# Cross attention four units behind self attention, and one normalisation for a half of both

**Profiler page.** How to read it: one execution, slowest core, us unless ns; L and a number is a source line. 1 busy time by engine, 2 the same in 40 slices (tenths; PEclk the granted TensorE clock), 3 DMA queues, 4 the chain that set the end, 5 groups by cost and what they waited for, 6 DMA issues and landing times. The chain is left out here.

```text
span 1831.1 us, 51868 instructions
## 1 busy us (share of the span) xinstructions
PE 1580.2 (86%) x20148; PEld 1223.0 (67%) x20148; DVE 1607.5 (88%) x2767; ACT 1194.9 (65%) x2041; POOL 917.6 (50%) x891
## 2 busy tenths in 40 slices
PE   0179999999999999999999999985899999686899
PEld 0157888888888888888888888863344344332788
DVE  5658999999999999999999999974699699799887
ACT  0046778787777777777777777764565699543332
POOL 5025877787787777878778777874000000000000
PEclk9789999999999999999999999986899999898899
DMA  3034443434344343444444434321347537462465
GB/s 100 12 98 114 128 123 109 133 113 122 109 128 127 106 134 116 118 118 122 131 111 128 122 110 121 103 84 51 142 177 302 214 135 265 180 219 79 166 228 180
DMA packets 226025, 246.20 MB, mean 134 GB/s; under 512 B 51696, under 2 KB 184064, under 8 KB 225792
## 3 DMA queue, kind: packets, MB, share of 16 engines
q1 hardware_dynamic: 225792, 243.02, 42.0%
HBM read 137.11 MB, written 99.35 MB: 129 GB/s over the span
## 5 line engine op out<-in xcount | busy, mean ns | idle before, releaser
L1012 POOL TENSOR_TENSOR self_p_lo<-self_p,self_p_hi 128x512 f16<-128x512 f32 x256 | 297.1, 1161 | 112.0 <-ACT self_p L738 111.8
L998 POOL TENSOR_TENSOR cross_u<-cross_y,cross_mx 128x480 f32<-128x480 f32 x256 | 252.9, 988 | 136.0 <-DVE cross_mx L865 135.0
L1012 POOL TENSOR_TENSOR cross_p_lo<-cross_p,cross_p_hi 120x512 f16<-120x512 f32 x256 | 297.1, 1161 | 6.0 <-ACT cross_p L738 6.0
L1135 PE MATMUL banks<-x_hl,w_gu_t 128*128 128x512 f16 x528 | 204.1, 387 | 46.2 <-PEq L1197 15.3
L1065 POOL PARTITION_ALL_REDUCE stats<-stats x5 | 1.8, 357 | 416.3 <-DVE stats L1058 403.1
L736 ACT ACTIVATE self_p_hi<-banks 128x512 f16<-128x512 f32 x256 | 152.3, 595 | 84.6 <-PE banks L606 84.5
L1136 PE MATMUL banks<-x_hl,w_gu_t 128*128 128x512 f16 x528 | 204.4, 387 | 0.0
L1137 PE MATMUL banks<-x_hl,w_gu_t 128*128 128x512 f16 x528 | 204.0, 386 | 0.0
L736 ACT ACTIVATE cross_p_hi<-banks,shift 120x512 f16<-120x512 f32 x256 | 179.2, 700 | 15.2 <-PE banks L606 14.7
L851 DVE SCALAR_TENSOR_TENSOR self_u<-banks,self_mx 128x512 f32<-128x512 f32 x256 | 177.0, 691 | 8.8
L846 DVE TENSOR_REDUCE self_mx<-banks 128x4 f32<-128x512 f32 x256 | 174.3, 681 | 10.1 <-PE banks L572 9.5
(11 more groups left out here) (212 smaller groups left out, 5239.3 us busy)
## 6 DMA issues: line engine op xcount, KB each, us to landing
q_stack<-q_scratch SPq DMA_DIRECT2D x192, 128.0 KB, 2.7
q_scratch<-q_t SPq DMA_DIRECT2D x64, 256.0 KB, 2.7
x_scratch<-x SPq DMA_DIRECT2D x64, 256.0 KB, 2.1
x_hl<-x_parts_scratch SPq DMA_DIRECT2D x28, 512.0 KB, 5.0
k_blk<-k_scratch SPq DMA_DIRECT2D x192, 64.0 KB, 2.7
raw_gate_scratch<-stage SPq DMA_DIRECT2D x16, 768.0 KB, 3.3
slot_in<-raw_gate_scratch SPq DMA_DIRECT2D x16, 768.0 KB, 4.2
up_scratch<-f_up SPq DMA_DIRECT2D x12, 768.0 KB, 4.1
```

The costliest lines, as they stand in the source:

```text
L998: pool.tensor_tensor(C.u[:, r, :].rearrange("p (h n) -> p h n", h=HU), C.y[:, r, :].rearrange("p (h n) -> p h n", h=HU), C.mx[:, r, :].uns ...
L1012: pool.tensor_tensor(att_.p_lo[0:n, kk % 4, :], att_.p32[0:n, kk % 2, :], att_.p_hi[0:n, kk % 4, :], ALU.subtract).then_inc(att_.s_lo, 1)
L1135: pe.matmul(bank, w_gu_t[:, k, 0, cols], hi, start=k == 0, stop=False)
```

**Old kernel.**

- median of three runs: 1829.22 us (1828.81 to 1834.48)
- profiled execution: 1832.92 us, span 1831.1 us
- busy VectorE / TensorE / ScalarE / GpSimd: 88% / 86% / 65% / 50% of the span
- last maximum of h (end of the attention part): at 1276.81 us
- `normalise`, reciprocal, window 200 to 1200 us: 114 of 248 ns
- `normalise`, product, the same window: 114 of 425 ns
- reading x1 back and adding the projection (L939): 692 ns each

**Task.**

```python
x = x + self_attn(layernorm(x))           # causal, window of 64
x = x + cross_attn(ctx, ctx, layernorm(x), mask)
x = x + ffn(layernorm(x))                 # 4-bit weights, 16-bit activations, maxima over all of x

# in both attentions, per head
logits = q @ k.T / sqrt(16)               # masked
out = softmax(logits) @ v                 # heads side by side, then out @ Wo + bo
```

**Patch.** Cross attention lags self attention by 4 units and no longer by 2, so that both finish a half of the tokens in the same unit (2 and 6). Their weighted values lie in adjacent PSUM banks, and one reciprocal and one product now normalise a half of each. In the first passes and the last ones the call covers just the attention that is running. The jobs are dealt out anew: D1 and D2 (transposes and output projection of cross attention) go to units 0 and 1 of the next pass, D3 (transposes of h) to unit 5, X1 and X2 (context) to units 3 and 7. The DMAs of x1, x2, h, the context and k2 move with them in SyncE's order; x1 is reloaded in the middle of a pass.

```diff
-CROSS_LAG = 2
+CROSS_LAG = 4
-JOBS = [["P1", "X1"], ["P3"], ["P2"], ["D3", "B1"], ["X2", "B2"], ["D1"], ["P4", "B3"], ["B4", "D2"]]
+JOBS = [["P1", "D1"], ["P3", "D2"], ["P2"], ["B1", "X1"], ["B2"], ["D3"], ["P4", "B3"], ["B4", "X2"]]
-         "X1": MID, "X2": MID, "D1": END, "D2": END, "D3": LAST}
+         "X1": MID, "X2": MID, "D1": LAST, "D2": LAST, "D3": LAST}
-BANK_JOBS = [["P1", "P3", "D3", "X2", "D1", "B3", "D2"], ["X1", "P2", "B1", "B2", "P4", "B4"]]
+BANK_JOBS = [["P1", "P3", "P2", "X1", "D3", "B3", "X2"], ["D1", "D2", "B1", "B2", "P4", "B4"]]
...
+        both_o = sb("both_o", [P, NT, 2, D], F32, a)
+        both_den = sb("both_den", [P, 2, HEADS], F32, a)
+        A.o = [both_o[:, t, 0, :] for t in range(NT)]
+        C.o = [both_o[:, 1 - t, 1, :] for t in range(NT)]
...
-                        if it.has(SELF - 1):
-                            sp.wait_ge(s_job["X1"], it.batch(SELF - 1) + 1)
+                        if it.has(MID - 1):
+                            sp.wait_ge(s_job["X1"], it.batch(MID - 1) + 1)
                         sp.dma_start(ctx_sb[:, :], ctx_in[b]).then_inc(s_ctx, 16)
...
+                    if it.has(LAST):
+                        b = it.batch(LAST)
+                        sp.wait_ge(s_got["D2"], b + 1)
+                        sp.dma_start(x2_d[b], x2[:, :, :]).then_inc(s_x2w, 16)
+                    if it.has(END):
+                        b = it.batch(END)
+                        if it.has(END - 1):
+                            sp.wait_ge(s_got["D2"], b)
+                        sp.wait_ge(s_x1w, 16 * (b + 1))
+                        sp.dma_start(x1_back[:, :, :], x1_d[b]).then_inc(s_x1b, 16)
...
-                        if k == 1 and it.has(LAST):
+                        if k == 3 and it.has(LAST):
                             apply_norm(LN3, h, x2, it.batch(LAST), "D3", it.has(LAST - 1))
...
-                    for att_, job_name, off, b, t, kk in todo:
-                        dve.wait_ge(att_.s_pv, unit(b, kk))
-                        dve.reciprocal(att_.den[:, :], o3[att_][:, :, HD]).then_inc(att_.s_den, 1)
-                    for att_, job_name, off, b, t, kk in todo:
-                        dve.wait_ge(att_.s_den, b * NT + (t + 1))
-                        if it.has(off - 1):
-                            dve.wait_ge(s_job[job_name], b)
-                        dve.tensor_tensor(att_.o[:, t, :].rearrange("p (h d) -> p h d", h=HEADS),
-                                          o3[att_][:, :, 0:HD],
-                                          att_.den[:, :].unsqueeze(2).to_broadcast([P, HEADS, HD]),
-                                          ALU.mult).then_inc(att_.s_o, 1)
+                    if k not in (2, 6):
+                        return
+                    off, kk = lag(SELF, k, 3)
+                    off2, kk2 = lag(CROSS, k, 3 + CROSS_LAG)
+                    first, end = (0 if it.has(off) else 1), (2 if it.has(off2) else 1)
...
+                    e, which = kk // (UNITS // NT), slice(first, end)
+                    o4 = psum[:, OUT_BANKS, 0:HEADS * (HD + 1)].rearrange("p a (h d) -> p a h d", h=HEADS)[:, which]
...
+                    dve.reciprocal(both_den[:, which, :], o4[:, :, :, HD]).then_inc(s_den, 1)
+                    dve.wait_ge(s_den, event)
+                    dve.tensor_tensor(both_o[:, e, which, :].rearrange("p a (h d) -> p a h d", h=HEADS),
+                                      o4[:, :, :, 0:HD],
+                                      both_den[:, which, :].unsqueeze(3).to_broadcast([P, end - first, HEADS, HD]),
+                                      ALU.mult).then_inc(s_o, 1)
```

More of the change, by code:

```diff
@@ L372, in __init__ @@
                 self.mx = sb(f"{name}_mx", [P, 2, HU], F32, a)
-                self.den = sb(f"{name}_den", [P, HEADS], F32, a)
-                self.o = sb(f"{name}_o", [P, NT, D], F32, a)
                 self.o_t = sb(f"{name}_o_t", [P, NC, 2, SEQ], F16, a)
@@ L383, in __init__, with normalised @@
                 self.s_pv = sem(f"{name}_pv_done")
-                self.s_den = sem(f"{name}_den_ready")
-                self.s_o = sem(f"{name}_o_ready")
         A = Attention("self", SELF, 0, P, 0, 2, 4)
         C = Attention("cross", CROSS, CROSS_LAG, CTX, 1, 3, 5)
+        OUT_BANKS = slice(4, 6)
+        both_o = sb("both_o", [P, NT, 2, D], F32, a)
+        both_den = sb("both_den", [P, 2, HEADS], F32, a)
+        A.o = [both_o[:, t, 0, :] for t in range(NT)]
+        C.o = [both_o[:, 1 - t, 1, :] for t in range(NT)]
+        s_den = sem("denominators_inverted")
+        s_o = sem("weighted_values_normalised")
+        def normalised(att_, b, t):
+            return 2 * (b - att_.stage) + 1 + t if att_ is A else 2 * (b - CROSS + 1) + t
         C.y = sb("cross_y", [P, 2, HU * CTX], F32, a)
@@ L467, in body @@
                         sp.dma_start(x_in[:, it.par(LOAD), :, :], x_d[b]).then_inc(s_x[it.par(LOAD)], 16)
-                    if it.has(SELF):
-                        b = it.batch(SELF)
-                        if it.has(SELF - 1):
-                            sp.wait_ge(s_job["X1"], it.batch(SELF - 1) + 1)
+                    if it.has(MID):
+                        b = it.batch(MID)
+                        if it.has(MID - 1):
+                            sp.wait_ge(s_job["X1"], it.batch(MID - 1) + 1)
                         sp.dma_start(ctx_sb[:, :], ctx_in[b]).then_inc(s_ctx, 16)
@@ L477, in body @@
                         sp.dma_start(x_mid[:, :, :], x_d[b]).then_inc(s_xm, 16)
[L478 to L481, removed]
                     if it.has(PREP):
@@ L485, in body @@
                         store_parts(k_d[b], k_t, s_kst)
[L486 to L489, removed]
                     if it.has(PREP):
@@ L501, in body @@
                         b, par = it.batch(MID), it.par(MID)
[L502 to L505, removed]
                         sp.wait_ge(s_got["B2"], b + 1)
                         sp.dma_start(x1_d[b], x1[:, :, :]).then_inc(s_x1w, 16)
-                        sp.wait_ge(s_k2st, 16 * (b + 1))
-                        load_k(k2_blk[:, par], k2_d[b], s_k2blk)
+                    if it.has(LAST):
[8 more added lines that the diff above has]
+                        sp.dma_start(x1_back[:, :, :], x1_d[b]).then_inc(s_x1b, 16)
+                    if it.has(LAST):
+                        b = it.batch(LAST)
+                        sp.wait_ge(s_hi["D3"], b + 1)
+                        sp.dma_start(h_d[b], h_t[:, :, :]).then_inc(s_hw, 16)
                     if it.has(PREP):
@@ L519, in body @@
                         store_parts(q2_d[b], q2_t, s_q2st)
[L520 to L525, removed]
+                        sp.wait_ge(s_got["X2"], b + 1)
+                        store_parts(k2_d[b], k2_t, s_k2st)
+                        if it.has(MID - 2):
+                            sp.wait_ge(C.s_scores, unit(b - 2, UNITS - 1))
+                        sp.wait_ge(s_k2st, 16 * (b + 1))
+                        load_k(k2_blk[:, par], k2_d[b], s_k2blk)
                         sp.wait_ge(s_q2st, 16 * (b + 1))
@@ L620, in weighted_values @@
                     if g == 0 and (t or it.has(off - 1)):
-                        pe.wait_ge(att_.s_o, b * NT + t)
+                        pe.wait_ge(s_o, normalised(att_, b, t - 1))
                     for q in range(HU):
@@ L643, in transpose_tiles @@
                             last = pe.transpose(bank[:, c * SEQ + t * P:c * SEQ + (t + 1) * P],
-                                                src[:, t, c * P:(c + 1) * P], ident[:, :])
+                                                src[t][:, c * P:(c + 1) * P], ident[:, :])
                     return last
@@ L657, in job @@
                         pe.wait_ge(LN1.s_done, b + 1)
-                        last = transpose_tiles(bank, xn)
+                        last = transpose_tiles(bank, [xn[:, t, :] for t in range(NT)])
                     elif name in ("P2", "P3"):
@@ L672, in job @@
                         att_ = A if name == "B1" else C
-                        pe.wait_ge(att_.s_o, NT * (b + 1))
+                        pe.wait_ge(s_o, normalised(att_, b, NT - 1))
                         last = transpose_tiles(bank, att_.o)
@@ L683, in job @@
                         pe.wait_ge(LN2.s_done, b + 1)
-                        last = transpose_tiles(bank, xn2)
+                        last = transpose_tiles(bank, [xn2[:, t, :] for t in range(NT)])
                     elif name == "B4":
@@ L704, in job @@
                         pe.wait_ge(LN3.s_done, b + 1)
-                        last = transpose_tiles(bank, h)
+                        last = transpose_tiles(bank, [h[:, t, :] for t in range(NT)])
                     last.then_inc(s_job[name], 1)
@@ L867, in normalise @@
                 def normalise(it, k):
[L869 to L875, removed]
@@ new lines, in normalise @@
+                    off, kk = lag(SELF, k, 3)
+                    off2, kk2 = lag(CROSS, k, 3 + CROSS_LAG)
```

(19 more changed lines are left out.)

**After the run.** The edit cost 1.6% of the run time.

The changed kernel takes 1859.60 us in the median of four runs (1859.29 to 1862.16); the kernel before took 1831.85 us beside it (four runs, 1828.81 to 1834.95). The ratio is 1.0157, with a 95% interval of 1.0136 to 1.0177: it is slower. The forecast was 1813 us.

A forecast was written before the change was run, and what follows sets the result against it. The prediction took VectorE to set the pace in the attention pass, with TensorE waiting. From 1829.2 us it took 20 us for joined halves and added 4 us for ends and waits: 1813 us, range 1804 to 1823.

The forecast's parts named there:

- VectorE sets the pace, and what it is spared shows in the end: Attention pass: VectorE runs almost without a gap for 35.12 us, so VectorE time that goes should show in the end.
- TensorE has one or two microseconds a pass in hand: Attention pass: TensorE waited 15.6 us before the mask matmul over some eleven passes; this slack limits the gain from VectorE.
- the strongest way to a slower kernel: Units 1 and 7: added projections put TensorE behind, VectorE waits 1 us in 32 passes, 1845 us; slower had chance 0.06.
- A joined half saves 0.34 us, 20 us in all: Attention normalisation: two halves cost 1.24 us, joined 0.9 us; 59 of 64 halves are joined, about 20 us.
- the 0.26 us forecast: Joined product: grows by about 0.26 us, as 512 elements take 0.68 us and 256 take 0.42.
- by little: Joined reciprocal: forecast to grow only by little, with no separate figure, within 0.9 us for joined reciprocal and product.
- Fill (the first passes), drain (the last ones) and the waits by the new order cost 4 us: Ends: two more lone cross units, two more lone self units, plus waits by the new job order, about 4 us.
- two waits of 1.30 us and as much again: Ends: VectorE waits 1.30 us for scores in each of two lone cross units; as much again for fill and order.
- The reload of x1 in the middle of the pass is off the path: x1 load: moves a half pass ahead of its reader and lands in some 2 us, so it costs nothing.

**Why the prediction was wrong.**

The forecast was 1813 us, 16 us faster than the kernel before, and the kernel took 1859.6 us. The main cause of the slower kernel is the new place of X2, the projections of the context. It went from unit 4 to unit 7, behind the projection B4, and there TensorE ends it so late that VectorE stands up to 0.86 us in every pass for ScalarE's copy of it; over 26 passes the trace shows 20.8 us of this wait. Moving only X2 back to unit 4 (with a third buffer for the cross values) took the pass from 35.78 to 34.92 us and the time from 1859.6 to 1828.8 us, 0.3% below the kernel before (ratio 0.9970, 0.9956 to 0.9984).

Point by point:

- *VectorE sets the pace, and what it is spared shows in the end.* Right in part. With X2 back, the one wait of 0.2 us or more that was left was the old one of 0.21 us, but the pass was 34.92 us against 35.12 before, so of the 0.52 us that VectorE is spared in a pass only 0.20 us showed. Some 0.2 us of the rest is lost at the turn of the pass, where the first maximum of self attention started 0.04 us after TensorE's scores for it ended.
- *TensorE has one or two microseconds a pass in hand*, so that waits by the new order of the jobs, with the fill and the drain, were put at 4 us in all. This is the step that failed. TensorE does wait that long in every pass, but that time lies in other units and cannot be used in unit 7. From the end of the product of unit 6, TensorE, ScalarE and the semaphores between them needed 5.24 us until the cross values were copied, and VectorE had 4.38 us of work to fill it. The prediction named this very case as the strongest way to a slower kernel, at 1 us a pass and 1845 us, and gave a slower kernel a chance of 6%. Laying the instructions of unit 7 end to end (weighted values, scores, 14 matmuls of B4 and 21 of X2, two copies) could have shown it.
- *A joined half saves 0.34 us, 20 us in all.* Too large. Two halves went from 1.24 to 0.99 us, 0.25 us a pair and some 15 us over 59 pairs. The product grew from 425 to 691 ns, the 0.26 us forecast. The reciprocal was to grow "by little" and went from 248 to 348 ns. With the four instructions apart in the same units, they took 1.06 us and the kernel 1867.05 us, so only 0.07 us of the 0.25 comes from joining them.
- *Fill (the first passes), drain (the last ones) and the waits by the new order cost 4 us.* Too small, also without the waits for X2. Its own terms, two waits of 1.30 us and as much again, make 5.2 us. In the changed kernel the ends cost 14.2 us: pass 4 starts 3.7 us later, and the way from pass 30 to the last maximum of h takes 10.5 us more. With X2 back in unit 4 they cost 5.0 us: pass 4 starts 1.6 us earlier (216.7 against 218.3 us), and the drain takes 144.6 us against 138.0. TensorE's granted clock in the drain was 0.88 of full before, 0.83 in the changed kernel and 0.87 with X2 back, so a part of the 10.5 us may be the clock; that was not tested. The first softmax maximum comes 3.3 us later in the changed kernel. With the projection of q in another bank than that of k it came 2.8 us earlier, and 1.1 us earlier where X2 was moved too, but in neither did the time show it clearly.
- *The reload of x1 in the middle of the pass is off the path.* Right: the wait of its reader is 0.21 us for TensorE, as before, in both kernels. The load itself was put at 2 us, though; from issue to landing it took 4.2 us before and 3.2 us in the changed kernel (medians of 32).

By these terms the attention part ends 28.5 us later: between pass 4 and pass 30, 26 times -0.52 is -13.5 us of work, the wait for X2 is +20.8 us, and the remaining 6.9 us lie in short gaps and in passes unlike the typical one; the fill adds 3.7 us and the drain 10.5 us. The fill, the drain and the gaps were not tested one by one. Without the X2 wait 5 us by the medians are left of a forecast of 16, and they are not the joining's alone. From pass 4 to pass 30 that kernel takes 11.9 us less than the kernel before; 5.2 us of it is the shorter typical pass (26 times 0.20), and 6.7 us comes from passes that are longer than the typical one, above all the six of over 36 us, at a granted clock of 0.95, that the kernel before has and this one does not. The ends take back 5.0 us.

**What to carry to other kernels.**

Slack is worth something only in the unit where it lies. Before a job is moved in a static order, add up the chain in its new place, from the last release by the busiest engine to the moment at which that engine needs the result, and set it against that engine's own work in between. Here a unit's weighted values and scores, 35 matmuls of two projections and two copies took 5.24 us after a release against 4.38 us, though TensorE had time left over the whole pass. And where two small instructions are joined, price their fixed part from a place where they run back to back: a pair with a wait between them costs more than joining will give back.

**What the runs showed of the hardware that was not expected.**

**A VectorE reciprocal grows much faster with its elements than a product.** Of the changed kernel in 200 to 1200 us, by shape (count, busy us and mean ns, idle us before):

```profile
L898 DVE TENSOR_TENSOR both_o<-banks,both_den 128x512 f32<-128x512 f32 x55 | 38.0, 691 | 1.9
...
L896 DVE RECIPROCAL both_den<-banks 128x32 f32<-128x32 f32 x55 | 19.2, 348 | 0.0
```

Before, 16 elements took 248 ns and 32 now take 348: 6.3 ns an element. Two separate reciprocals of 16 elements, one behind the other, were busy for 0.36 us together, 0.11 us more than one. The product's 256 further elements took 266 ns (425 to 691), 1.04 ns an element. The Trainium skill, "VectorE: DVE Perf Modes", section "First, the fixed hardware budget", says that the reciprocal is an iterative divide with a repeat count of 8; the trace agrees in kind, at about six times the cost of an element of a product.

**TensorE's clock fell after a stop of 1.4 us inside an otherwise busy pass.** In the kernel before, two passes, the first of them one of the six between pass 4 and pass 30 that took over 36 us (busy time and count of TensorE, weight loads, VectorE, ScalarE, GpSimd, then the granted clock, DMA share and GB/s):

```profile
784.15:820.42 36.27, 34.40 (x547) 30.14 (x544) 33.97 (x73) 27.49 (x57) 27.84 (x28) 0.95 0.39 112
749.00:784.10 35.10, 33.12 (x550) 29.05 (x547) 33.60 (x73) 27.52 (x58) 27.82 (x28) 1.00 0.41 121
```

TensorE's timeline in the slow one:

```profile
807.65 0.41 PE L567 MATMUL banks<-mask_b,ident_b 128*64 128x512 bf16 x2 [1.41 <-DVE self_u L851]
...
809.20 0.27 PE L539 MATMUL banks<-w,xn_t 128*128 128x256 f16 x1
809.31 0.30 PE L540 MATMUL banks<-w,xn_t 128*128 128x256 f16 x1
809.42 0.41 PE L538 MATMUL banks<-w,xn_t 128*128 128x256 f16 x1
809.62 0.42 PE L539 MATMUL banks<-w,xn_t 128*128 128x256 f16 x1
```

The granted clock of that pass is 0.95 of full; it is 0.95 in all six long passes and 1.00 in the other twenty. From 809.42 us on, the starts of the same matmuls lie 0.21 us apart and no longer 0.11, which is the step from 2.4 to 1.2 GHz, and the pass took 36.27 us instead of 35.12. The Trainium skill, "TensorE: Matmul & The Clock Gate", section "What's actually happening", says that the clock is gated by how busy the engine has been recently; the trace is in line with it, as the fall came 1.8 us after the stop. The same stop of 1.4 us stands in the neighbouring pass at full clock, so the stop is no sufficient condition. The changed kernel has five passes of over 36 us, also at 0.95, between pass 4 and pass 30. With X2 in unit 4, TensorE's longest stop for `self_u` was 1.2 us and no pass there took over 35.3 us. That a shorter stop keeps the clock up is thus in line with the runs, but it was not tested by itself; an estimate of its worth to the kernel before is up to 7 us (six passes of some 1.15 us more than the typical one).
